# A conditioned block in eight runs: the last two runs' xhat turned on VectorE by squares of 32 and put together through DRAM, in place of transposes on TensorE

### What is the reference?

```python
emb = dot(silu(t), ada_w) + ada_b
shift_msa, scale_msa, gate_msa, shift_mlp, scale_mlp, gate_mlp = split(emb, 6, axis=-1)
norm = ln(x) * (1.0 + scale_msa[:, None]) + shift_msa[:, None]
h = gelu(dot(norm, ssm_w1) + ssm_b1, approximate=False)
x = x + gate_msa[:, None] * (dot(h, ssm_w2) + ssm_b2)
norm2 = ln(x) * (1.0 + scale_mlp[:, None]) + shift_mlp[:, None]
hf = gelu(dot(norm2, ff_w1) + ff_b1, approximate=True)
x = x + gate_mlp[:, None] * (dot(hf, ff_w2) + ff_b2)
```

### What was edited?

For runs 6 and 7 the transposes on TensorE go. VectorE transposes each tile of xhat in squares of 32x32 (`turn_squares`) into the tile squares; the queue of SyncE stores it to DRAM in four pieces and, after all four, loads it back as turned, with features on the partitions (`turn`). The splits into norm_hi and norm_lo read turned instead of PSUM. The tokens of these runs stand in another order among the columns, so that the down projection takes every second column of h_hi and h_lo (`tile_cols`). On ScalarE and VectorE, and in the queue of SyncE, some work is reordered.

```diff
+        squares = sb("squares", [P, D // SQ, HALVES, SQ, CT])
+        turned = sb("turned", [P, KD, GT])
...
+        def features_of(i, hb, k):
+            if i < TURNED:
+                return ps_tr[hb][:, k, :]
+            return turned[:, k, :].rearrange("q (p e) -> q p e", p=P // SQ)[:, :, CT * SQ * hb:CT * SQ * (hb + 1)]
+        def by_squares(i, cols):
+            return cols if i < TURNED else cols.rearrange("q (p e) -> q p e", p=P // SQ)
+        def tile_cols(i, t, hidden):
+            if i < TURNED:
+                return hidden[:, P * t:P * (t + 1)]
+            return hidden[:, cols_of(t // CT)].rearrange("q (r c) -> q c r", c=CT)[:, t % CT, :]
...
+            def turn(i):
+                rows = xhat_scratch[i - TURNED].rearrange("(c q) (p e) -> p q c e", q=SQ, p=P // SQ)
+                sp.wait_ge(squares_ready, TILES * (i - TURNED + 1))
+                for p in range(P // SQ):
+                    sp.dma_start(rows[p], squares[SQ * p:SQ * (p + 1), :, :, :, :].rearrange("q c h j t -> q c (h j t)")
+                                 ).then_inc(squares_stored[i - TURNED], 16)
+                if i > TURNED:
+                    sp.wait_ge(norm_lo_ready, norm_count(i - 1, HALVES - 1))
+                sp.wait_ge(squares_stored[i - TURNED], 16 * (P // SQ))
+                sp.dma_start(turned[:, :, :], xhat_scratch[i - TURNED].rearrange("(k q) t -> q k t", q=P)
+                             ).then_inc(turned_loaded[i - TURNED], 16)
...
+            turn(6)
+            store(4, 0)
+            turn(7)
+            store(4, 1)
...
         # ScalarE, split_norm(i)
+                if i >= TURNED:
+                    act.wait_ge(turned_loaded[i - TURNED], 16)
...
             hidden_pair(5, 0)
+            hidden_pair(5, 2)
             split_norm(6)
-            hidden_pair(5, 2)
             normalise(7)
 
             hidden_pair(6, 0)
+            gelu(6, 2)
             split_norm(7)
-            hidden_pair(6, 2)
+            gelu(6, 3)
+            split_h(6, 2)
+            split_h(6, 3)
...
         # VectorE
+            def turn_squares(i):
+                if i > TURNED:
+                    dve.wait_ge(squares_stored[i - 1 - TURNED], 16 * (P // SQ))
+                for t in range(TILES):
+                    dve.wait_ge(xhat_ready[i], t + 1)
+                    dve.transpose(squares[:, :, t // CT, :, t % CT], xhat[:, i % 2, t, :].rearrange("p (c j) -> p c j", j=SQ)
+                                  ).then_inc(squares_ready, 1)
...
+            turn_squares(6)
             ln_stats(7, whole)
             split_h(5, 0)
             split_h(5, 1)
             apply_gate(4, 0)
+            split_h(5, 2)
+            split_h(5, 3)
             split_norm(6, 0)
             split_norm(6, 1)
-            split_h(5, 2)
-            split_h(5, 3)
 
             apply_gate(4, 1)
+            turn_squares(7)
             split_h(6, 0)
             split_h(6, 1)
             apply_gate(5, 0)
...
         # TensorE, down_tile(i, t, dst)
-                    pe.matmul(dst, h_hi[:, i % 2, m, rows], w_down_hi[n][:, m, :], start=(m == 0), stop=False)
+                    pe.matmul(dst, tile_cols(i, t, h_hi[:, i % 2, m, :]), w_down_hi[n][:, m, :], start=(m == 0), stop=False)
...
             down(4, 0)
-            transpose_xhat(6, 0)
-            transpose_xhat(6, 1)
             up(5, 2)
             up(5, 3)
             down(4, 1)
...
             down(5, 0)
-            transpose_xhat(7, 0)
-            transpose_xhat(7, 1)
             up(6, 2)
```

More of the change, by code:

```diff
@@ L28, in conditioned_block_kernel @@
     gate_scratch: bass.AP,
+    xhat_scratch: bass.AP,
     out: bass.AP,
@@ L49, in conditioned_block_kernel @@
     BY_HALVES = 2
+    TURNED = 6
+    SQ = 32
     SLOT = 32
@@ L161, in conditioned_block_kernel @@
         transposed = sem("transposed")
+        squares_ready = sem("squares_ready")
+        squares_stored = [sem(f"squares_stored{i}") for i in range(TURNED, RUNS)]
+        turned_loaded = [sem(f"turned_loaded{i}") for i in range(TURNED, RUNS)]
         norm_hi_ready = sem("norm_hi_ready")
@@ L264, in _, with store @@
                 spread_gates(i)
-            for i in range(NG, LAST):
-                for hb in range(HALVES):
[L268 to L272, removed]
+            def turn(i):
[9 more added lines that the diff above has]
+                             ).then_inc(turned_loaded[i - TURNED], 16)
+            def store(i, hb):
+                b = HALVES * group_of(i) + hb
+                sp.wait_ge(residual_done, half_count(i, hb))
+                sp.dma_start(out[b].rearrange("(p c) f -> p (c f)", c=CT),
+                             xres[:, group_of(i), tile_span(hb), :].rearrange("p c f -> p (c f)")
+                             ).then_inc(out_stored, 16)
+            turn(6)
+            store(4, 0)
+            turn(7)
+            store(4, 1)
+            for i in range(5, LAST):
+                for hb in range(HALVES):
+                    store(i, hb)
             for t in range(TILES):
@@ L298, in split_norm @@
                     act.wait_ge(up_done, chunk(i - 2, M[layer_of(i - 2)] - 1))
+                if i >= TURNED:
+                    act.wait_ge(turned_loaded[i - TURNED], 16)
                 for hb in range(HALVES):
-                    act.wait_ge(transposed, half_count(i, hb))
+                    if i < TURNED:
+                        act.wait_ge(transposed, half_count(i, hb))
                     for k in range(KD):
-                        act.activation(norm_hi[:, i % 2, k, cols_of(hb)], ps_tr[hb][:, k, :], ACT.Identity,
-                                       scale=scale[:, k, half_count(i, hb) - 1:half_count(i, hb)]
+                        act.activation(by_squares(i, norm_hi[:, i % 2, k, cols_of(hb)]), features_of(i, hb, k),
+                                       ACT.Identity, scale=scale[:, k, half_count(i, hb) - 1:half_count(i, hb)]
                                        ).then_inc(norm_hi_ready, 1)
@@ L418, in split_norm @@
                     dve.scalar_tensor_tensor(
-                        norm_lo[:, i % 2, k, cols_of(hb)], ps_tr[hb][:, k, :],
+                        by_squares(i, norm_lo[:, i % 2, k, cols_of(hb)]), features_of(i, hb, k),
                         scale[:, k, half_count(i, hb) - 1:half_count(i, hb)],
-                        norm_hi[:, i % 2, k, cols_of(hb)].bitcast(F32),
+                        by_squares(i, norm_hi[:, i % 2, k, cols_of(hb)].bitcast(F32)),
                         ALU.mult, ALU.subtract).then_inc(norm_lo_ready, 1)
+            def turn_squares(i):
[5 more added lines that the diff above has]
+                                  ).then_inc(squares_ready, 1)
             def split_h(i, m):
@@ L737, in down_tile @@
             def down_tile(i, t, dst):
-                n, rows = layer_of(i), slice(P * t, P * (t + 1))
+                n = layer_of(i)
                 for m in range(M[n]):
@@ L741, in down_tile @@
                         pe.wait_ge(h_lo_ready, chunk(i, m))
-                    pe.matmul(dst, h_hi[:, i % 2, m, rows], w_down_hi[n][:, m, :], start=(m == 0), stop=False)
-                    pe.matmul(dst, h_hi[:, i % 2, m, rows], w_down_lo[n][:, m, :], start=False, stop=False)
-                    mm = pe.matmul(dst, h_lo[:, i % 2, m, rows], w_down_hi[n][:, m, :],
+                    pe.matmul(dst, tile_cols(i, t, h_hi[:, i % 2, m, :]), w_down_hi[n][:, m, :], start=(m == 0), stop=False)
+                    pe.matmul(dst, tile_cols(i, t, h_hi[:, i % 2, m, :]), w_down_lo[n][:, m, :], start=False, stop=False)
+                    mm = pe.matmul(dst, tile_cols(i, t, h_lo[:, i % 2, m, :]), w_down_hi[n][:, m, :],
                                    start=False, stop=(m == M[n] - 1))
@@ L932 @@
     args.append(nc.dram_tensor("gate_scratch", (2, B, 2, D), _mybir.dt.float32, kind="Internal").ap())
+    args.append(nc.dram_tensor("xhat_scratch", (2, D, 2 * x.shape[1]), _mybir.dt.float32, kind="Internal").ap())
     args.append(nc.dram_tensor("out_0_dram", arrays["in_x_dram"].shape, _mybir.dt.float32, kind="ExternalOutput").ap())
```

### Where does the old version spend its time?

How to read it: one execution, slowest core, us unless ns; L and a number is a source line. 1 busy time by engine, 2 the same in 40 slices (tenths; PEclk the granted TensorE clock), 3 DMA queues, 4 the chain that set the end, 5 groups by cost and what they waited for, 6 DMA issues and landing times.

```text
span 93.4 us, 1754 instructions
## 1 busy us (share of the span) xinstructions
PE 86.4 (92%) x587; PEld 75.4 (81%) x587; DVE 57.8 (62%) x157; ACT 63.1 (68%) x142; POOL 63.4 (68%) x81
## 2 busy tenths in 40 slices
PE   5987899999959999989999999999999999999960
PEld 3766676798739979959898998989989888999960
DVE  1463896994975794796795679440872605523660
ACT  0955459998992999968999996977387079500000
POOL 5676489597497699999989949999750194053100
PEclk9999999999999999999999999999999999999998
DMA  2999999008999950000000000020202020002422
GB/s 34 334 326 285 384 396 344 22 14 179 363 411 418 421 233 11 0 0 0 0 0 0 7 0 0 0 112 0 112 23 97 0 92 20 0 0 112 158 90 97
DMA packets 5720, 11.89 MB, mean 127 GB/s; under 512 B 1024, under 2 KB 1536, under 8 KB 5712
## 3 DMA queue, kind: packets, MB, share of 16 engines
q1 hardware_dynamic: 5072, 11.31, 34.2%
q10 hardware_dynamic: 432, 0.28, 1.0%
q0 software_dynamic: 208, 0.20, 0.9%
HBM read 9.65 MB, written 2.13 MB: 126 GB/s over the span
## 4 chain that ended last, share of the span: by engine, by line
PE 53%; DMA 14%; POOL 14%; DVE 7%; issue 5%; ACT 2%; SPq 2%; POOLq 0%
PE ps_up L709 8%; DMA xres<-in_x_dram 7%; PE ps_up L705 7%; PE ps_up L704 7%; PE ps_down L744 7%; PE ps_down L743 7%; PE ps_down L742 7%; DMA gate<-gate_scratch 5%; POOL xres L623 5%; POOL xres L630 3%; PE ps_tr L692 3%; DVE norm_lo L418 3%; POOL rstd L598 3%; DVE stats L403 2%; DMA gate_scratch<-gate_rows 2%
## 5 line engine op out<-in xcount | busy, mean ns | idle before, releaser
L630 POOL TENSOR_TENSOR xres<-xres,branch 128x512 f32<-128x512 f32 x14 | 17.9, 1293 | 11.9 <-DVE branch L436 11.9
L312 ACT ACTIVATE ps_up<-ps_up,up_bias 128x256 f32<-128x256 f32 x48 | 19.4, 471 | 5.8 <-PE ps_up L709 5.8
L426 DVE TENSOR_TENSOR h_lo<-ps_up,h_hi 128x512 fp32r<-128x512 f32 x24 | 15.5, 683 | 12.4 <-ACT h_hi L319 12.3
L742 PE MATMUL ps_down<-w_down_hi,h_hi 128*128 128x256 f32 x80 | 22.9, 286 | 0.0
L743 PE MATMUL ps_down<-w_down_lo,h_hi 128*128 128x256 f32 x80 | 22.6, 283 | 0.0
L744 PE MATMUL ps_down<-w_down_hi,h_lo 128*128 128x256 f32 x80 | 22.6, 283 | 0.0
L623 POOL TENSOR_TENSOR xres<-xres,gate 128x512 f32<-128x512 f32 x16 | 20.5, 1304 | 1.1 <-DMA gate<-gate_scratch 1.1
L704 PE MATMUL ps_up<-norm_hi,w_up_lo 128*128 128x512 f32 x44 | 17.9, 407 | 1.0 <-DVE up_bias L471 1.0
L403 DVE BATCH_NORM_STATS2 stats<-xres 128x6 f32<-128x256 f32 x32 | 11.8, 416 | 10.3 <-POOL xres L630 5.7
L705 PE MATMUL ps_up<-norm_hi,w_up_hi 128*128 128x512 f32 x44 | 17.3, 393 | 0.0
L292 ACT ACTIVATE xhat<-xres,mean_rstd,rstd 128x256 f32<-128x256 f32 x28 | 14.8, 630 | 2.6 <-POOL mean_rstd L603 2.6
(11 more groups left out here) (75 smaller groups left out, 106.4 us busy)
## 6 DMA issues: line engine op xcount, KB each, us to landing
gate<-gate_scratch SPq DMA_DIRECT2D x8, 512.0 KB, 8.1
xres<-in_x_dram SPq DMA_DIRECT2D x8, 256.0 KB, 7.1
out_dram<-xres SPq DMA_DIRECT2D x6, 256.0 KB, 2.0
ada_sb<-in_ada_w_dram SPq DMA_DIRECT2D x5, 256.0 KB, 7.7
w_up<-in_ff_w_dram SPq DMA_DIRECT2D x1, 512.0 KB, 8.9
w_down<-in_ff_w_dram SPq DMA_DIRECT2D x1, 512.0 KB, 6.1
out_dram<-xres SPq DMA_DIRECT2D x4, 128.0 KB, 2.6
ada_sb<-in_ada_w_dram ACTq DMA_DIRECT2D x1, 256.0 KB, 4.2
```

Source lines behind the costliest of these rows:

```text
L312: act.activation(area, area, (ACT.Gelu, ACT.Gelu_apprx_tanh)[n], bias=up_bias[n][:, m, b:b + 1]).then_inc(gelu_done, 1)
L426: dve.tensor_tensor(h_lo[:, i % 2, m, :], ps_up[bank(i, m)][:, :], h_hi[:, i % 2, m, :].bitcast(F32), ALU.subtract).then_inc(h_lo_ready, 1)
L630: pool.tensor_tensor(dst, dst, branch[:, i % 2, hb, :, :], ALU.add).then_inc(residual_done, 1)
L742: pe.matmul(dst, h_hi[:, i % 2, m, rows], w_down_hi[n][:, m, :], start=(m == 0), stop=False)
```

### What were the times without the change?

| | |
|---|---|
| time, median of 3 runs | 95.53 us (95.45 to 95.68) |
| profiled execution, its own time | 95.18 us |
| its span in the profile | 93.4 us |
| granted TensorE clock | 0.997 of full speed |
| PE (TensorE) busy | 86.4 us, 92% |
| DVE (VectorE) busy | 57.8 us, 62% |
| ACT (ScalarE) busy | 63.1 us, 68% |
| POOL (GpSimd) busy | 63.4 us, 68% |
| DMA | 11.89 MB, mean 127 GB/s |

### What happened to the run time?

Run time went up by 3.9%.

| | before | changed |
|---|---|---|
| time, median of 5 runs each | 95.68 us (95.45 to 97.50) | 99.37 us (98.85 to 100.94) |
| ratio, 95% interval | | 1.0394 (1.0336 to 1.0452) |
| profiled execution: its time, its span | 95.18, 93.4 us | 100.2, 97.8 us |
| granted TensorE clock, profiled execution | 0.997 | 0.965 |

Slower by about 3.7 us, where +0.5 us was predicted (96.1 us, from the 95.53 us known then).

The account below looks back on a forecast made before the run. TensorE was taken to bound the kernel from 50 us on. The 1.74 us of transposes saved was outweighed by a 2.2 us stall at run 6, run 7 adding nothing: +0.5 us, 96.1 us, range 94.2 to 99.0.

Parts of the forecast that it names:

- The saving of 1.74 us: TensorE, runs 6 and 7: sixteen transposes removed give 1.74 us, 0.87 us of it for run 7's eight.
- The turns on VectorE: VectorE, run 6: free at 52.23 us, four turns at 0.42 us each end near 53.9 us.
- The weights taken with a stride of two: Down projections of both runs: strided weight loads priced at nothing, without a row; the reason for a long upper end.
- The stall of run 6: Ahead of run 6's up projection: TensorE wants norm_hi at 60.4 us, gets it at 62.6, stands still about 2.2 us.
- The step from 2.0 us for 256 KB to 3.1 for 512 KB: Trip through DRAM: doubling the bytes gives about 3.1 us per leg, plus 0.7 us for small pieces.
- the landed tile: Run 6's trip: turned, loaded back from DRAM, was forecast to land near 61.0 us.
- The first step that failed: Run 6's up projection: only the wait for norm_hi was priced, about 2.2 us, eating both savings: +0.5 us.
- The second step that failed: Run 7: xhat near 64.7 us, turned near 72.2, norm_hi near 73.8, wanted at 73.8; nothing more lost or gained.
- The premise that every late operand of TensorE counts in full: From 50 us on: the chain is unbroken TensorE matmuls, so work removed and late operands both count in full.

Follow-up runs that it names:

- the last two experiments: Changed kernel with GpSimd's additions held until run 6's norm_lo is written: with turned loaded early from other numbers, ratio 0.9963; with both trips kept, 1.0297.
- run 7 untied: Changed kernel with run 7's xhat normalised ahead of run 6's norm_hi and turned ahead of run 6's norm_lo: 99.25 us, ratio 1.0348.

### Why was the prediction wrong?

Slower was forecast, by 0.5 us, and slower it is, by 3.7. The main cause: xhat of runs 6 and 7 reaches TensorE too late by way of VectorE and DRAM, and on that way VectorE's norm_lo of run 6 is held up by GpSimd. With both trips kept but GpSimd held back, the kernel stayed 3.0% slower than before; with the trips taken off the wait (the tile loaded early, with other numbers) but GpSimd free, 2.3% slower; with both removed, 0.4% faster. That taking away both removes the whole loss of 3.9% is clear of the noise; how it is shared out is less so, as the intervals of the first two overlap each other's and the changed kernel's. Both causes lie over the same operands, so that their shares don't simply add: in the profiled stretch from run 6's xhat to the end, one execution each, the trips cost 3.1 us with GpSimd held back and 1.6 us with it free, GpSimd 1.1 us with the trips and 2.6 us without.

In the changed kernel the delay travels on two paths that reach run 7's up projection within 0.33 us of each other. One is TensorE's own: 2.36 us of stall ahead of run 6's up projection, 2.04 us more for its first two banks (0.31 us of wait for norm_lo, about 1.5 us at half clock, the restart), 0.33 us of wait and 0.24 us of restart at run 7, less the 1.74 us saved; this makes 3.2 of the 3.4 us. The other is the two trips, one behind the other, from 53 to 77.5 us. So mending one path alone brought little: with the stall filled with matmuls of zeros the kernel was 4.4% slower than before, with run 7's xhat and turns put ahead of run 6's splits 3.5%, with both 2.1%.

Point by point:

- The saving of 1.74 us by sixteen transposes gone from TensorE was right. The kernel with both causes removed was 0.8 us under before in that stretch, which is 1.74 less one wait of 0.71 us for norm_hi and about 0.2 us of restart (the first matmul behind a wait holds the chain for 0.47 us where its like hold it for 0.23).
- The turns on VectorE, priced at 0.42 us each, took 0.40. The weights taken with a stride of two were priced at nothing without a row. A strided weight load of run 7's down projection took 195 ns against 192 before, and from run 7's first up matmul to the end of the span the kernels took 20.26 and 20.03 us, a difference that the one restart of 0.24 us covers.
- The stall of run 6 was right: TensorE was said to stand still 2.2 us, and stood 2.36. Luck had a part in it. The turns ended 0.3 us sooner than forecast (53.6 us, less the late start) and the trip from first issue to landed tile took 7.2 us in place of 6.9. The step from 2.0 us for 256 KB to 3.1 for 512 KB had no row behind it; the stores took 3.7 us, the loads 3.5 and 4.2. The prediction's own terms give 60.8 us for the landed tile, not the 61.0 written, and 60.8 is what was measured, less the late start. Likewise its sum gives 96.0 us, not 96.1.
- The first step that failed is what came behind that stall. The prediction priced only the wait for norm_hi and let run 6's up projection run on as before. It took 4.78 us for two banks in place of 2.74. Filling the stall with matmuls of zeros brought the full clock back and no time, as TensorE then waited longer for norm_lo and for run 7 (0.89 and 1.54 us).
- The second step that failed is run 7 "just in time". The prediction took 7.5 us from the end of run 7's xhat to the landed tile. It took 10.0 (65.61 to 75.61 us): 2.0 until its squares were turned, as VectorE came to them only behind run 6's norm_lo and a gating operation, 3.7 for the stores, 4.2 for the load. Norm_hi of run 7 was ready at 77.40 us, which is 76.4 less the 1.04 us by which this execution was late before the change acts, against the 73.8 predicted. Either failed step would have cost most of the loss alone: with run 7 truly in time the kernel was still 3.5% slower, and with the stall filled and the clock at full 4.4%.
- What was never looked at is where norm_lo reads. The change moves its first operand from PSUM to SBUF, so that it reads two SBUF operands; 475 ns became 1505 for the one that fell on an addition of GpSimd's. In the kernel before, norm_lo ran beside GpSimd at full speed (four in 1.65 us from 56.89 us on, GpSimd adding from 57.13). No run separates the second SBUF operand from the other order of columns that came with it.
- The premise that every late operand of TensorE counts in full holds only while TensorE's string is the longest path. In the changed kernel it no longer was.
- Of the 3.7 us, 3.2 are in the spans (97.1 us, the median of five, against 93.9, the median of the thirteen executions of the kernel before measured beside the last two experiments). The other 0.5 or so lie outside them: time less span was 1.77 to 1.85 us in the executions of the kernel before whose span is on record, and 1.95 to 2.44 in those of the changed one. With the two loads taken away it was still 1.84 to 2.39, so they are not the reason; what is stays open.

The Trainium skill, page "SBUF — State Buffer", section "SBUF: two separate sides", states that a VectorE operation with two SBUF inputs and a GpSimd operation that reads SBUF share a pair of ports under an exclusive lock, held for the whole instruction by the one that starts first. The runs agree on who waits: with the tile loaded early, the four operations took 4.27 us with GpSimd free and 1.67 us with it held back. With it free its additions show the same from the other side: the one that began ahead of any norm_lo took 1.28 us, the two that began while a norm_lo was still ending took 1.48 and 1.45.

The Trainium skill, page "DMA: Bandwidth & Descriptors", section "Anatomy of one DMA", puts a transfer (of another issuing path) at about 2.0 us fixed, most of it until the write is confirmed, and bytes over 436 GB/s. For 512 KB that is an estimate of 3.2 us; the loads here took 3.5 and 4.2 us. The loads of 4.2 to 4.6 us, in three of the profiles, are those with a store of the output issued 0.4 us behind them; where that store came 1.3 us behind, run 7's load took 3.6 and 3.7. No run took the store away.

### What carries over to other kernels?

Work taken off the busiest engine pays only if its replacement arrives by the time the engine asks; count the whole way, and count it again for the next round if anything in an engine's fixed order ties that round to this one (here 10 us where 7.5 were allowed). When an operand moves from PSUM to SBUF, list which VectorE operations now read two SBUF operands, and what GpSimd does in those microseconds. A stall or a half clock seen in the trace is not yet a loss: fill it, and see whether the end moves, and try again once the path beside it is shorter (here filling gained nothing alone and 0.8 us with run 7 untied).

### What did the runs show of the hardware?

- VectorE's scalar_tensor_tensor on 128x256 float32 took 475 ns with one operand in PSUM, GpSimd adding or not; with both in SBUF 482 ns alone and up to 1.58 us beside GpSimd's additions. Four in a row took 1.67 or 4.27 us.
- A transpose by squares of 32 of 128x256 float32, written with a step of two elements, took 0.40 us.
- 512 KB through DRAM and back took 3.7 us for the stores (four of 128 KB in 512-byte pieces, each issue holding the queue 0.3 to 0.5 us) and 3.5 to 4.6 us for the load.
- After a stand of 2.36 us TensorE's granted clock fell to half for about 3.4 us in the changed kernel's profile, and so it did after one of 2.67 us with run 7 untied. After one of 2.38 us in the same place, with GpSimd held back, it stayed at full. What decides between the two is open.
